# A decoder layer on one core: the calls of all engines unrolled in a new order up to the twelfth expert unit

## What was changed

The loops are written out as single calls, and the calls of TensorE, VectorE, ScalarE and GpSimd are put in a new order up to the twelfth expert unit; the later units keep their order, and SyncE's transfers keep theirs. The helpers stay as they are, but for norm_p2 of tile 7, which goes from VectorE to GpSimd. Among the moves: VectorE does softmax2_sum before softmax2_max in the tiles of the cross attention from the second on; TensorE does a part or all of output2 before some of the transposes of the third norm; GpSimd splits the down weights and the first expert weights ahead of its second norm, and expert weights 2 and 3 inside the cross attention. The diff, cut:

```diff
@@ GpSimd
-            for i in range(STEPS):
-                if 2 <= i < NT + 2:
-                    norm_scale(1, i - 2, 1.0 + LN_EPS, LN_EPS * LN_EPS)
-                    norm_apply(1, i - 2, xn2[:, i - 2, :])
-                if 3 <= i < 3 + RING:
-                    split_weights(i - 3, i - 3, 0)
...
-                if NT + 3 <= i < 2 * NT + 3:
-                    norm_scale(2, i - NT - 3, 1.0, LN_EPS)
-                    norm_apply(2, i - NT - 3, xn3[:, (i - NT - 3) % 2, :])
-                if NT + 2 <= i < 2 * NT:
-                    norm_p2(pool, i - NT - 1)
...
+            norm_p2(pool, 0)
+            norm_scale(1, 7)
+            norm_apply(1, 7)
+            split_weights(2, 2, 0)
+            norm_p2(pool, 1)
+            norm_scale(2, 0)
+            norm_apply(2, 0)
+            norm_p2(pool, 2)
+            split_weights(3, 3, 0)
+            norm_scale(2, 1)
+            norm_apply(2, 1)
+            norm_p2(pool, 3)
...
+            norm_p2(pool, 7)
+            norm_scale(2, 6)
+            norm_apply(2, 6)
@@ VectorE
-                if t == NT - 1:
-                    dve.wait_ge(pn2_s, t)
-                    norm_p2(dve, t)
...
-            for i in range(NT + 2, 2 * NT):
-                if NT + 3 <= i:
-                    residual2(i - NT - 3)
-                    norm_stats(2, i - NT - 3)
-                softmax2_max(i - NT)
-                softmax2_sum(i - NT - 1)
-                if NT + 3 <= i:
-                    split_x3(i - NT - 3)
...
+            residual2(1)
+            norm_stats(2, 1)
+            softmax2_sum(3)
+            softmax2_max(4)
+            split_x3(0)
+            split_x3(1)
+            residual2(2)
+            norm_stats(2, 2)
+            softmax2_sum(4)
+            softmax2_max(5)
@@ TensorE
-                transpose_p2(i - NT - 2)
-                if NT + 3 <= i:
-                    transpose_xn3(i - NT - 3)
-                output2(i - NT - 2, 0)
-                output2(i - NT - 2, 1)
-                if NT + 3 <= i:
-                    logits(i - NT - 3)
...
+            transpose_p2(2)
+            scores2(5)
+            logits(0)
+            output2(2, 0)
+            transpose_xn3(1)
+            output2(2, 1)
+            transpose_p2(3)
+            scores2(6)
+            logits(1)
+            transpose_xn3(2)
+            output2(3, 0)
+            output2(3, 1)
+            logits(2)
+            transpose_p2(4)
+            output2(4, 0)
+            output2(4, 1)
+            transpose_xn3(3)
```

More of the change, by code:

```diff
@@ L432, in _ @@
                 sp.dma_start(gu_w[:, n, 1, :], sh_up_w[:, n * F:(n + 1) * F]).then_inc(gu_l[n], 16)
-            for e in range(RING - NSH):
-                load_expert(e, NSH + e)
+            load_expert(0, 2)
+            load_expert(1, 3)
             sp.dma_start(dn_w[:, 0:NSH, :], sh_down_w.rearrange("(e f) d -> f e d", f=F)).then_inc(dn_l, 16)
@@ L456, in write_rows @@
                 sp.dma_start(comb_rows[:, c * CHUNK:(c + 1) * CHUNK], combT[:, c * CHUNK:(c + 1) * CHUNK]).then_inc(rows_s, 16)
-            for n in range(RING, 2 * RING):
-                load_next(n)
+            load_next(4)
+            load_next(5)
+            load_next(6)
+            load_next(7)
             sp.wait_ge(f_ready, unit_no[("kv", NPAIR - 1)] + 1)
@@ L464, in _ @@
             write_rows(0)
[L465 to L468, removed]
-            write_rows(1)
[L470 to L476, removed]
+            spread_combine(0)
+            spread_combine(1)
+            spread_combine(2)
+            spread_combine(3)
+            load_next(8)
+            load_next(9)
+            write_rows(1)
+            spread_combine(4)
+            spread_combine(5)
+            spread_combine(6)
+            spread_combine(7)
+            spread_combine(8)
+            spread_combine(9)
+            load_next(10)
+            spread_combine(10)
+            spread_combine(11)
+            load_next(11)
+            spread_combine(12)
+            spread_combine(13)
+            load_next(12)
+            spread_combine(14)
+            spread_combine(15)
+            load_next(13)
+            spread_combine(16)
+            spread_combine(17)
+            load_next(14)
+            spread_combine(18)
+            spread_combine(19)
+            load_next(15)
+            spread_combine(20)
+            spread_combine(21)
+            load_next(16)
+            spread_combine(22)
+            spread_combine(23)
+            load_next(17)
+            spread_combine(24)
+            spread_combine(25)
+            spread_combine(26)
+            spread_combine(27)
+            spread_combine(28)
+            spread_combine(29)
             ot = out.rearrange("b (n p) d -> (b n) p d", p=P)
@@ L499, in _, with norm_scale @@
         def _(pool):
-            def norm_scale(n, t, scale, eps):
+            def norm_scale(n, t):
+                scale, eps = (1.0 + LN_EPS, LN_EPS * LN_EPS) if n == 1 else (1.0, LN_EPS)
                 pool.wait_ge(mv_s[n], t + 1)
@@ L616, in _ @@
             rms(1)
+            rms(2)
             causal_mask()
-            rms(2)
             value_ones()
             rms(3)
-            late_constants()
-            for i in range(STEPS):
-                if 2 <= i < NT + 2:
-                    norm_scale(1, i - 2, 1.0 + LN_EPS, LN_EPS * LN_EPS)
-                    norm_apply(1, i - 2, xn2[:, i - 2, :])
-                if 3 <= i < 3 + RING:
-                    split_weights(i - 3, i - 3, 0)
[L628 to L635, removed]
-                if NT + 3 <= i < 2 * NT + 3:
-                    norm_scale(2, i - NT - 3, 1.0, LN_EPS)
-                    norm_apply(2, i - NT - 3, xn3[:, (i - NT - 3) % 2, :])
-                if NT + 2 <= i < 2 * NT:
-                    norm_p2(pool, i - NT - 1)
+            split_down(0)
@@ new lines, in _ @@
+            split_weights(0, 0, 0)
+            split_down(1)
+            split_down(2)
+            split_down(3)
+            split_down(4)
+            split_down(5)
+            split_down(6)
+            split_down(7)
+            norm_scale(1, 0)
+            norm_scale(1, 1)
+            norm_scale(1, 2)
+            norm_apply(1, 0)
+            bias_times_gate()
+            split_down(8)
+            norm_apply(1, 1)
+            norm_apply(1, 2)
+            norm_scale(1, 3)
+            late_constants()
@@ new lines, in _ @@
+            norm_scale(1, 4)
+            norm_apply(1, 3)
+            split_weights(1, 1, 0)
+            norm_scale(1, 5)
+            norm_apply(1, 4)
+            norm_apply(1, 5)
+            norm_scale(1, 6)
+            norm_apply(1, 6)
+            add_bias()
+            norm_p2(pool, 0)
[6 more added lines that the diff above has]
+            norm_p2(pool, 2)
@@ new lines, in _ @@
+            split_weights(3, 3, 0)
+            norm_scale(2, 1)
+            norm_apply(2, 1)
+            norm_p2(pool, 3)
+            norm_scale(2, 2)
+            norm_apply(2, 2)
+            norm_p2(pool, 4)
+            norm_scale(2, 3)
+            norm_apply(2, 3)
+            norm_p2(pool, 5)
+            norm_scale(2, 4)
+            norm_apply(2, 4)
+            norm_p2(pool, 6)
+            norm_scale(2, 5)
+            norm_apply(2, 5)
+            norm_p2(pool, 7)
+            norm_scale(2, 6)
@@ L643, in rest_weights @@
+            norm_apply(2, 6)
+            norm_scale(2, 7)
+            norm_apply(2, 7)
             def rest_weights(n):
@@ L658, in _ @@
             scale_act(pool, 7)
[L659 to L662, removed]
+            scale_act(pool, 8)
+            scale_act(pool, 9)
+            scale_act(pool, 10)
+            rest_weights(10)
+            scale_act(pool, 11)
+            scale_act(pool, 12)
+            rest_weights(11)
+            scale_act(pool, 13)
+            scale_act(pool, 14)
+            rest_weights(12)
+            scale_act(pool, 15)
+            scale_act(pool, 16)
+            rest_weights(13)
+            scale_act(pool, 17)
+            scale_act(pool, 18)
+            rest_weights(14)
+            scale_act(pool, 19)
+            scale_act(pool, 20)
+            rest_weights(15)
+            scale_act(pool, 21)
+            scale_act(pool, 22)
+            rest_weights(16)
+            scale_act(pool, 23)
+            scale_act(pool, 24)
+            rest_weights(17)
+            scale_act(pool, 25)
+            scale_act(pool, 26)
+            scale_act(pool, 27)
+            scale_act(pool, 28)
+            scale_act(pool, 29)
         @block.scalar
@@ L844, in _ @@
             copy_v(3)
[L845 to L858, removed]
@@ L859, in _ @@
-            copy_p1T(NT - 1)
-            for u in units_of(NT, 0):
-                copy_fold(u)
-            exp2(0)
[L863 to L872, removed]
-                if NT + 3 <= i:
[L874 to L877, removed]
+            exp1(0)
@@ new lines, in _ @@
+            copy_fold(("kv", 2))
+            copy_fold(("kv", 3), 0)
```

(483 more changed lines are left out.)

23 lines of the change are left out of this document (12 added, 11 removed).

## What the kernel has to compute

```python
x = x + attn(layernorm(x), w_qkv, ln_w, w_proj)              # groups of 32, 16 heads of 8
x = x + xattn(layernorm(x), ctx_1024, ln_gamma, ln_beta, w_q, w_kv, w_out, b_out, gate)
x = x + ffn(layernorm(x), router_w, bias, gate_w, up_w, down_w, sh_gate_w, sh_up_w, sh_down_w)

# xattn: softmax(q k^T) v, projected, + b_out, times tanh(gate)
# ffn:   scores = sigmoid(x @ router_w.T); 2 of 4 groups, then 4 of 16 experts, weights made to sum to 2.5
y = jnp.einsum('etf,efd->etd', silu(h) * u, down_w)
routed = jnp.einsum('etd,te->td', y, combine)
sh = silu(x @ sh_gate_w) * (x @ sh_up_w) @ sh_down_w
```

## Baseline

| what | before |
|---|---|
| time, median of 3 | 193.84 us |
| profiled execution | 193.8 us, span 192.1 us |
| TensorE busy | 176.5 us (92%) |
| VectorE busy | 141.4 us (74%) |
| ScalarE busy | 107.6 us (56%) |
| GpSimd busy | 120.1 us (63%) |
| norm_p2 on GpSimd, L487 | 7 times, 1902 ns each |
| norm_p2 on VectorE, L487 | once, 1226 ns |
| softmax2_max, L1017 and L1021 | 8 times, 1201 and 1224 ns |
| softmax2_sum, L1027 | 8 times, 1207 ns |
| half of a weight split on GpSimd, L646 | 14 times, 810 ns |
| granted TensorE clock | 0.999 of full speed |

### Its profile

One profiled execution on the slowest core, in us unless ns is written; L12 is line 12 of the kernel. 1 busy time (PEld: TensorE's weight loads), 2 busy tenths in 40 slices (PEclk: granted clock), 3 DMA queues, 4 the chain that ended last, 5 costly groups with the idle time before them and its releaser, 6 DMA issues.

```text
span 192.1 us, 4580 instructions
## 1 busy us (share of the span) xinstructions
PE 176.5 (92%) x1685; PEld 132.8 (69%) x1685; DVE 141.4 (74%) x309; ACT 107.6 (56%) x211; POOL 120.1 (63%) x177
## 2 busy tenths in 40 slices
PE   5899989999799889999987989999999999999992
PEld 5678776667665547677776856666668888888882
DVE  5784485878886896989898869994456776776565
ACT  6458687666774554444585465352346556655550
POOL 4484699855675626665654313017999999998800
PEclk9999999999999999999999999999999999999999
DMA  5986400001113000000000000617993654400003
GB/s 149 306 236 174 123 3 5 2 3 31 31 44 110 3 0 0 0 0 3 2 0 0 3 0 9 249 31 216 367 291 92 212 157 157 137 21 0 0 2 109
DMA packets 17718, 15.75 MB, mean 82 GB/s; under 512 B 2224, under 2 KB 13568, under 8 KB 17568
## 3 DMA queue, kind: packets, MB, share of 16 engines
q1 hardware_dynamic: 16832, 15.13, 25.6%
q10 hardware_dynamic: 864, 0.33, 0.6%
HBM read 14.86 MB, written 0.59 MB: 80 GB/s over the span
## 4 chain that ended last, share of the span: by engine, by line
PE 64%; DVE 13%; ACT 8%; POOL 8%; issue 6%; DVEq 0%; POOLq 0%
PE banks L1488 5%; PE banks L1527 4%; PE banks L1509 4%; PE banks L1514 4%; PE banks L1512 4%; PE banks L1510 4%; PE banks L1513 4%; PE banks L1511 4%; PE banks L1316 3%; POOL kbd L487 3%; PE banks L1531 3%; PE banks L1532 3%; PE banks L1530 3%; DVE sum L1027 3%; DVE mx L1017 2%
## 5 line engine op out<-in xcount | busy, mean ns | idle before, releaser
L770 ACT ACTIVATE s<-banks 128x512 f32<-128x512 f32 x36 | 21.3, 598 | 29.9 <-PE banks L1511 29.6
L495 POOL TENSOR_TENSOR act<-act,vbd 128x512 f32<-128x512 f32 x14 | 22.2, 1587 | 2.6 <-DMA vbd<-comb_rows 1.4
L646 POOL TENSOR_TENSOR gu_lo<-gu_w,gu_hi 128x256 fp32r<-128x256 f32 x14 | 11.3, 810 | 16.1 <-ACT gu_hi L776 16.1
L487 POOL TENSOR_TENSOR kbd<-kbd,rs 128x1024 f32<-128x1024 f32 x7 | 13.3, 1902 | 12.6 <-DVE rs L1031 12.6
L1151 DVE TENSOR_TENSOR act<-s,banks 128x512 f32<-128x512 f32 x20 | 13.6, 685 | 10.1 <-ACT s L770 7.5
L495 POOL TENSOR_TENSOR qk_fold<-qk_fold,vbd 128x512 f32<-128x512 f32 x12 | 19.1, 1600 | 0.8 <-DVE qk_fold L1151 0.4
L1151 DVE TENSOR_TENSOR qk_fold<-s,banks 128x512 f32<-128x512 f32 x16 | 10.9, 687 | 9.2 <-PE banks L1514 5.8
L1509 PE MATMUL banks<-x3hi,gu_lo 128*128 128x512 f32 x36 | 16.7, 465 | 0.3 <-DVE qk_fold L1151 0.3
L764 ACT COPY p2T<-banks 128x512 f32<-128x512 f32 x16 | 8.6, 588 | 14.3 <-PE banks L1476 14.2
L1488 PE MATMUL banks<-vo_fold,p2T 128*128 128x128 f32 x128 | 16.0, 278 | 0.5 <-ACT p2T L764 0.5
L1488 PEld LDWEIGHTS banks<-vo_fold,p2T 128*128 128x128 f32 x128 | 14.9, 191 | 1.3 <-ACT p2T L764 1.1
(11 more groups left out here) (178 smaller groups left out, 466.3 us busy)
## 6 DMA issues: line engine op xcount, KB each, us to landing
vbd<-comb_rows SPq DMA_DIRECT2D x30, 256.0 KB, 3.7
wkv_sb<-in_L_xattn_w_kv_dram SPq DMA_DIRECT2D x1, 1024.0 KB, 8.2
gu_w<-in_L_ffn_gate_w_dram SPq DMA_DIRECT2D x16, 64.0 KB, 2.7
gu_w<-in_L_ffn_up_w_dram SPq DMA_DIRECT2D x16, 64.0 KB, 3.0
vo_fold<-in_L_ffn_down_w_dram SPq DMA_DIRECT2D x1, 960.0 KB, 5.6
wq_sb<-in_L_xattn_w_q_dram SPq DMA_DIRECT2D x1, 512.0 KB, 5.9
wout_sb<-in_L_xattn_w_out_dram SPq DMA_DIRECT2D x1, 512.0 KB, 6.5
x<-in_x_dram SPq DMA_DIRECT2D x3, 128.0 KB, 3.0
```

What stands on the lines that cost most here:

```text
L487: engine.tensor_tensor(p2[:, t % 4, :, :], p2[:, t % 4, :, :], rs2[:, t % 2, :].unsqueeze(2).to_broadcast([P, H2, CTX]), ALU.mult).then_in ...
L495: engine.tensor_tensor(act_of(k), act_of(k), spread[:, j % SPREAD, :], ALU.mult).then_inc(scale_early if j < RING else scale_s, 1)
L770: sc.activation(sil[:, k % 2, :], bank[2 * (k % 2)], ACT.Silu).then_inc(sil_s, 1)
```

## Timing with the edit

The edit saved 2.6% of the run time.

The changed kernel takes 188.91 us, the median of 5 runs (188.50 to 189.13), against 193.89 us for the kernel before in the same job (193.64 to 194.96): a ratio of 0.974, 95% interval 0.9723 to 0.9756. The gain is 5.0 us; 2.8 us were forecast, and the time lies 0.1 us under the range.

The account below looks back on a forecast made before the run. The prediction took a four-engine loop to bound the cross attention, then TensorE, with TensorE already full in the experts. Its sum was 193.84 - 2.6 (cross attention) - 0.2 (attention) = 191.0 us, range 189.0 to 193.4 us.

Parts of the forecast that it names:

- The experts can't gain: Expert units: TensorE is busy 10.00 of 10 us from 140 to 150 us, so gain is possible only ahead of them.
- A loop over four engines sets the pace of the cross attention, and softmax2_max goes out of it: Cross attention: a 10.44 us turn covers two tiles; taking softmax2_max, 2.4 us, out leaves a loop of about 8.0 us.
- The pace then becomes TensorE's, a turn of two tiles takes 9.9 us instead of 10.44: Cross attention: TensorE's 9.9 us of work then limits a turn, gaining about 0.55 us each, 2.2 us over four turns.
- TensorE's output2 ahead of the transpose that waits for GpSimd helps too: Cross attention: on some tiles the new order also puts output2 before that transpose; no separate size was given.
- 2.6 us for the cross attention: Whole-stage gain: 2.2 us over four turns, taken as 2.6 us with gaps at the stage's beginning and end.
- 0.2 us for the new order of the attention: Attention: TensorE is over 90% busy and GpSimd's early splits only change places, so a gain of 0.2 us.
- The splits of weights 2 and 3 on GpSimd as the danger: Cross attention: about four 0.81 us instructions before norm_p2 and third norm could delay TensorE, giving 194.5 us; slower chance 0.14.
- norm_p2 of tile 7 on GpSimd about even: Moving it from VectorE costs 0.7 us of latency but frees 1.2 us of VectorE.

## Looking back

### Why the prediction was right in direction and for the cross attention, and wrong for the early part

The kernel went from 193.89 to 188.91 us. The main cause is that TensorE waits less for the other engines (its idle time fell from 15.6 to 11.6 us), in two places and in about equal parts: with only the calls from the cross attention on in the new order the kernel took 191.35 us (2.35 us less), and with only the part ahead of it (projections and attention), and the splits of weights 2 and 3 kept out of the cross attention, 191.20 us (2.56 us less).

- **The experts can't gain: right.** TensorE was busy 43.00 of 43.00 us in a long stretch of them, before and after.
- **A loop over four engines sets the pace of the cross attention, and softmax2_max goes out of it: right.** With softmax2_sum ahead of softmax2_max on VectorE, and nothing else changed, the kernel took 192.49 us (1.2 us less), and GpSimd left the chain there.
- **The pace then becomes TensorE's, a turn of two tiles takes 9.9 us instead of 10.44: right in size, and in the cause only for the first half.** The changed kernel's residuals of the first, third, fifth and seventh tile come at 71.1, 81.0, 90.5 and 101.5 us: turns of 9.9, 9.5 and 11.0 us, where the kernel before had 10.4, 10.4 and 11.2. From 69.0 to 83.2 us TensorE is busy all the time; from 83.2 to 97.0 us it is busy 13.03 of 13.80 us, and VectorE's maximum and ScalarE's copy stand in the chain. That the total came out so near is in part luck.
- **TensorE's output2 ahead of the transpose that waits for GpSimd helps too: right only with VectorE's swap.** TensorE's order alone made the kernel 3.0 us slower, 196.67 us: the same reordering puts scores2 (1.72 us) behind a transpose that waits for norm_p2, and a turn of the loop took 11.5 us. With both moves it took 191.96 us. The forecast looked only at what moved ahead of the wait, not at what moved behind it.
- **2.6 us for the cross attention: right in size.** With everything from the cross attention on in the new order the gain was 2.35 us; VectorE's swap and TensorE's order together, without the rest, gave 1.8 us.
- **0.2 us for the new order of the attention: this is the step that failed.** The part ahead of the cross attention gave 2.56 us. The new order of the projections alone gave 0.57 us of it (193.19 us), and the forecast had no term for them; so about 2.0 us lie in the attention. The forecast argued that TensorE was over 90% busy there, so that little was to be had. The share was read rightly (38.17 of 41.60 us, 92%), but the rest was never added up: of the first 70.1 us TensorE was idle for 7.5, of which 2.0 us is a wait at the start that both kernels have, and the rest waits and gaps of 0.7 us at most. The changed kernel is at the same place 2.4 us earlier with 5.8 us of idle time: 1.8 us of the lead is idle time, and 0.6 us is busy time, at the same number of matmuls but for one, for which no run shows a reason. So idle time does not account for the whole size. Where in the attention it happens the trace shows: VectorE's mask of tile 4 starts 0.3 us earlier than before (40.82 against 41.15 us), that of tile 7 3.2 us (50.4 against 53.6), and the cross attention's first maximum 2.7 us (56.4 against 59.1). In between TensorE runs the scores of tiles 5, 6 and 7 ahead of other products, and ScalarE the exponentials of these tiles ahead of copies of folds. Which engine's order does it was not tried; that cause stays open.
- **The splits of weights 2 and 3 on GpSimd as the danger: a real one, but not for this kernel.** With the new order of the early part and the old cross attention the kernel took 193.37 us: the split of weights 3 held the third norm up by 1.46 us, TensorE waited 1.9 us, and the 4 us behind that had a granted clock of 0.61 and 0.53. The split of weights 2 cost nothing to be seen there, as the lead of 2.9 us is still whole behind it. With the splits earlier the kernel took 191.20 us. In the changed kernel the split of weights 3 stands at the same place (75.38 to 76.80 us) and shows no cost, since the third norm is off the chain there: TensorE's wait for it is 0.2 us in all.
- **norm_p2 of tile 7 on GpSimd about even: not measured alone.** It took 1.90 us there, against 1.23 on VectorE. The Trainium skill, "GPSIMD Engine Reference", § 3.1, gives GpSimd 1.96 times VectorE's time for an add of two fp32 tensors at N = 2048. For this multiply of 128x1024 fp32 the traces have 1.55 times, and the measurement decides.

On the clock: in the kernel with the new early part and the old cross attention the granted clock fell behind the wait, not before it. By the Trainium skill, "TensorE: Matmul & The Clock Gate", § What's actually happening, the gate follows how busy TensorE has been of late. That trace agrees, as TensorE was busy 0.37 of 2 us ahead of the drop; the changed kernel, with no such gap in the cross attention, kept a granted clock of 1.00. But a wait of this length does not settle it: see the last section.

### What to carry to other kernels

Before you call a busy stage full, add up its waits and gaps: here 92% busy over 41.6 us left 3.4 us of idle time, and the new order of that stage was worth about 2.0 us, which showed whole at the end because all later stages only passed the time on. For each call that is moved, ask of both sides: what now runs before the wait, and what now runs behind it; a filler (here scores2) put behind a wait becomes part of the loop. A new order on one engine can cost 3.0 us alone and still gain together with one on another engine, so try them together as well as alone. When a loop is broken, ask which engine sets the pace next, and look again in each part of the stage.

### What the runs showed of the hardware that was not expected

With the new early part and the old cross attention, a single wait of TensorE of 1.9 us in the middle of a stretch at full clock was followed by 4 us with a granted clock of 0.61 and 0.53, and 16 matmuls took 3.4 us instead of 1.8. A split of 1.46 us thus cost 1.46 + (3.42 - 1.81) = 3.1 us in that profile; the same tile, from residual to residual, took 84.06 - 75.49 = 8.6 us with it and 81.42 - 75.87 = 5.6 us in the kernel that splits earlier. The clock did not fall in every run of the kernel: two runs with the clock at 1.0 took 192.6 and 192.8 us.

Nor does each such wait bring it down. In the kernel with TensorE's new order alone, TensorE waited 1.88 us for norm_p2 from 84.97 us on, and the granted clock stayed at 1.00 (busy us of PE, PEld, DVE, ACT and POOL, granted clock, DMA share and GB/s):

```profile
85.00:87.00 2.00, 0.15 (x1) 0.15 (x2) 1.90 (x5) 0.67 (x1) 1.92 (x2) 1.00 0.00 0
87.00:90.00 3.00, 3.00 (x17) 2.04 (x17) 2.60 (x3) 1.09 (x3) 1.49 (x5) 1.00 0.02 5
```

Its profile had a clock of 1.000 over the whole span, with two more waits of 1.5 and 1.4 us. So a wait of 1.9 us can be followed by a lower clock and need not be; what decides between the two no run here shows.
